# Neighbour sums from two 32-bit parts and a 32-bit mask, and a new order at four places

### Which function is being tuned?

```python
xp = einsum('bnd,do->bno', relu(layernorm(x)), W_proj)          # 8 heads x 32
scores = leaky_relu(a_src[:, :, :, None] + a_dst[:, :, None, :] + b_att, 0.2)
att = softmax(where(A > 0, scores, NEG_INF), axis=-1)
x = x + relu(einsum('bhij,bhjk->bhik', att, xh))
h = relu(layernorm(x))
# the second layer: 4 heads of 128, elu, then 1 head of 256
mask = (adj > 0) | eye(N)
h = elu(gat_layer(h, mask, W1, att_src1, att_dst1, b1, concat=True))
x = x + gat_layer(h, mask, W2, att_src2, att_dst2, b2, concat=False)
```

### Which lines change?

The values of V0[..., 1, :] are also held as two rounded 32-bit parts, U_high (ScalarE) and U_low (VectorE), and the transposed mask is also written as rounded 32-bit numbers, in the upper half of the tile GT, which is idle at that time. `all_lows` multiplies these instead of the byte mask and the three 16-bit parts. The 16-bit parts stay for `sums0`, which now waits for them by itself. Four places have a new order: the steps around the last head on ScalarE and VectorE, `top_c` and `differences_c` ahead of `outputs0(na, 1)` with `spread_top_c` ahead of `project0(nx, 0)`, and `bounds("b")` and the last `final` ahead of `rest` and `low_part`.

```diff
@@ -113,6 +113,8 @@
         LOW = sb("LOW", [P, NB, H0, 2, C0], BF16)
         HI, MID = upper_halves(v0_store), upper_halves(rest_store)
         PARTS = (HI, MID, LOW[:])
+        U_high = sb("U_high", [P, NB, H0, C0], F32R)
+        U_low = sb("U_low", [P, NB, H0, C0], F32R)
         rows_w = {"a": sb("rows_w0", [P, KB, LO + H0]), "b": sb("rows_w1", [P, KB, LO + H1])}
         cols_w = sb("cols_w2", [P, FB, 2])
         rows_w_high = sb("rows_w1_high", [P, KB, LO + H1], F32R)
@@ -151,6 +153,7 @@
         Hn = {"a": XN, "b": y_store[:, 0:NB * D].rearrange("p (b d) -> p b d", b=NB)}
 
         GT = [sb("GT_high", [P, FB, N], F32R), sb("GT_low", [P, FB, N], F32R)]
+        MASKR = [g[:, KB + half] for g in GT for half in range(NB // 2)]
         HT_a = sb("HT_a", [P, KB, N])
         HT_b = [g[:, 0:KB] for g in GT]
         heads = {"a": H0, "b": H1}
@@ -236,6 +239,8 @@
         s_u = signal("u_done", 2)
         s_rest = [signal(f"rest_done{half}") for half in range(2)]
         s_lo = signal("low_part", 2)
+        s_uh = signal("unscaled_high", 2)
+        s_ul = signal("unscaled_low", 2)
         s_lows = signal("lows_done", H0)
         s_glows = signal("glows_done", H0)
         s_sums = signal("sums_done", H0)
@@ -445,6 +450,8 @@
             def mask_transposed(n):
                 for half, (bk, use) in enumerate(((a_m, 5), (a_g, 1))):
                     act.wait_ge(bk.full.sem, bk.full.after(n, use))
+                    act.activation(GT[half][:, KB:FB, :],
+                                   bk.t[:].bitcast(BF16).rearrange("p (b i) -> p b i", b=2), ACT.Copy)
                     act.activation(MASKT[:, 2 * half:2 * half + 2, :],
                                    bk.t[:].bitcast(BF16).rearrange("p (b i) -> p b i", b=2),
                                    ACT.Copy, scale=F8_ONE).then_inc(bk.free.sem, 1)
@@ -492,6 +499,15 @@
 
                 act.wait_ge(b_m.free.sem, b_m.free.after(n, 3 + h))
                 act.activation(GT[0][:, h, :], EL[h % 2], ACT.Copy).then_inc(s_eh.sem, 1)
+
+            def unscaled_high(n, half):
+                act.wait_ge(s_den["a"].sem, s_den["a"].after(n, 1))
+                act.wait_ge(a_o[half].free.sem, a_o[half].free.after(n, 1))
+                if started(n) and half == 0:
+                    for bk in a_o:
+                        act.wait_ge(bk.full.sem, bk.full.after(n - 1, 3))
+                act.activation(U_high[:, 2 * half:2 * half + 2], V0[:, 2 * half:2 * half + 2, :, 1, :],
+                               ACT.Copy).then_inc(s_uh.sem, 1)
 
             def column_exps(n):
                 act.wait_ge(s_sd.sem, s_sd.after(n, 1))
@@ -528,18 +544,19 @@
                     if A:
                         head_sums(na, h + 1)
                         signs(na, h + 3)
+                    if NX and h == H1 - 1:
+                        h_transposed("a", nx, 0, a_m, 1)
                     if Bt and h >= 1:
                         elu_high(nb, h - 1)
                     if NX and h == 2:
                         normalize("a", nx, X[px], (2, 3))
                 if NX:
-                    h_transposed("a", nx, 0, a_m, 1)
-                if NX:
                     h_transposed("a", nx, 1, a_m, 2)
+                if A:
+                    signs(na, 7)
                 if Bt:
                     elu_exp(nb, 3)
                 if A:
-                    signs(na, 7)
                     head_sums(na, 5)
                     head_sums(na, 6)
                     head_sums(na, 7)
@@ -551,6 +568,7 @@
                         values2(nb, b)
                 if NX:
                     mask_transposed(nx)
+                    unscaled_high(nx, 0)
                 if A:
                     normalize("b", na, X1[pa], range(NB))
                 if NX:
@@ -558,6 +576,8 @@
                 if A:
                     h_transposed("b", na, 0, b_o[0], 1)
                     h_transposed("b", na, 1, b_o[1], 1)
+                if NX:
+                    unscaled_high(nx, 1)
 
             joints(joint)
 
@@ -723,6 +743,12 @@
 
                 dve.wait_ge(s_eh.sem, s_eh.after(n, h + 1))
                 dve.tensor_tensor(GT[1][:, h, :], EL[h % 2], GT[0][:, h, :].bitcast(F32), ALU.subtract).then_inc(s_gt.sem, 1)
+
+            def unscaled_low(n, half):
+
+                dve.wait_ge(s_uh.sem, s_uh.after(n, half + 1))
+                dve.tensor_tensor(U_low[:, 2 * half:2 * half + 2], V0[:, 2 * half:2 * half + 2, :, 1, :],
+                                  U_high[:, 2 * half:2 * half + 2].bitcast(F32), ALU.subtract).then_inc(s_ul.sem, 1)
 
             def h_low(n, k, bk):
 
@@ -887,9 +913,10 @@
                     outputs0(na, 0)
                 if Bt:
                     elu_low(nb, 2)
+                if A:
+                    weights_a(na, 7)
+                if Bt:
                     elu(nb, 3)
-                if A:
-                    weights_a(na, 7)
                 if NX:
                     if not started(nx):
                         fold("a", 0)
@@ -897,11 +924,11 @@
                     bounds("a", nx, a_m, 3)
                 if NX:
                     mask(nx)
-                if A:
-                    outputs0(na, 1)
                 if Bt:
                     top_c(nb)
                     differences_c(nb)
+                if A:
+                    outputs0(na, 1)
                 if NX:
                     scalars("a", nx, a_m, 4, None)
                 if Bt:
@@ -927,14 +954,16 @@
                     h_low(na, 0, b_o[0])
                     h_low(na, 1, b_o[1])
                 if NX:
+                    unscaled_low(nx, 0)
+                    unscaled_low(nx, 1)
                     scaled_values0(nx, 1)
+                if A:
+                    bounds("b", na, b_m, 1)
+                if Bt:
+                    final(nb, (3,))
+                if NX:
                     rest(nx)
                     low_part(nx)
-                if A:
-                    bounds("b", na, b_m, 1)
-                if Bt:
-                    final(nb, (3,))
-                if NX:
                     gate_low("a", nx)
                     diagonal(nx)
 
@@ -1069,15 +1098,14 @@
                 if blocks[0] == 0:
                     pe.wait_ge(a_m.free.sem, a_m.free.after(n, 5))
                     pe.wait_ge(a_g.free.sem, a_g.free.after(n, 1))
-                    pe.wait_ge(s_lo.sem, s_lo.after(n, 2))
+                    pe.wait_ge(s_ul.sem, s_ul.after(n, 2))
                 for b in blocks:
                     bk = a_o[b % 2]
                     claim(bk, n, 1 + b // 2)
-                    pe.ldweights(identb[:], tile_position=(0, 0))
                     for j in range(NB):
-                        for k in range(3):
-                            ins = pe.matmul(bk.t[:, 0:H0 * C0], MASKT[:, j, b * P:(b + 1) * P].bitcast(F8), PARTS[k][:, j, :, 1, :],
-                                            start=(j == 0 and k == 0), stop=(j == NB - 1 and k == 2))
+                        for k, part in enumerate((U_high, U_low)):
+                            ins = pe.matmul(bk.t[:, 0:H0 * C0], MASKR[j][:, b * P:(b + 1) * P], part[:, j],
+                                            start=(j == 0 and k == 0), stop=(j == NB - 1 and k == 1))
                     ins.then_inc(bk.full.sem, 1)
 
             def sums0(n, h):
@@ -1085,6 +1113,8 @@
                 bk = a_o[h % 2]
                 claim(bk, n, 3 + h // 2)
                 pe.wait_ge(s_w["a"].sem, s_w["a"].after(n, h + 1))
+                if h == 0:
+                    pe.wait_ge(s_lo.sem, s_lo.after(n, 2))
                 pe.ldweights(identb[:], tile_position=(0, 0))
                 for b in range(NB):
                     at = b * 2 * C0
@@ -1194,11 +1224,10 @@
                         project2(nb, b)
                 if NX:
                     transpose_scalars("a", nx, a_m, 3, a_m, 3)
+                if Bt:
+                    spread_top_c(nb)
                 if NX:
                     project0(nx, 0)
-                if Bt:
-                    spread_top_c(nb)
-                if NX:
                     project0(nx, 1)
                 if Bt:
                     spread_gate_c(nb)
```

More of the change, by code:

```diff
@@ L889, in joint @@
                     elu_low(nb, 2)
-                    elu(nb, 3)
                 if A:
                     weights_a(na, 7)
+                if Bt:
+                    elu(nb, 3)
                 if NX:
@@ L929, in joint @@
                 if NX:
+                    unscaled_low(nx, 0)
+                    unscaled_low(nx, 1)
                     scaled_values0(nx, 1)
-                    rest(nx)
-                    low_part(nx)
                 if A:
@@ L937, in joint @@
                 if NX:
+                    rest(nx)
+                    low_part(nx)
                     gate_low("a", nx)
@@ L1196, in joint @@
                     transpose_scalars("a", nx, a_m, 3, a_m, 3)
-                if NX:
-                    project0(nx, 0)
                 if Bt:
```

(1 more changed line is left out.)

### What did one profiled run look like?

How to read it: one execution, slowest core, us unless ns; L and a number is a source line. 1 busy time by engine, 2 the same in 40 slices (tenths; PEclk the granted TensorE clock), 3 DMA queues, 4 the chain that set the end, 5 groups by cost and what they waited for, 6 DMA issues and landing times.

```text
span 1232.7 us, 30486 instructions
## 1 busy us (share of the span) xinstructions
PE 1131.1 (92%) x12272; PEld 975.9 (79%) x12464; DVE 951.6 (77%) x2217; ACT 706.4 (57%) x1330; POOL 470.8 (38%) x559
## 2 busy tenths in 40 slices
PE   4668999999999999999999999999999999999876
PEld 2456879788887989888787978888797888878665
DVE  4477878796978879696887879698787969788472
ACT  3546657475575747566565756666574755756210
POOL 2333433443442444444343443434334434423200
PEclk9878999999999999999999999999999999999897
DMA  5010010111110011111001011100101110000000
GB/s 183 19 35 3 18 51 19 36 36 36 35 36 18 20 35 36 35 36 36 18 20 52 19 36 36 36 26 13 50 20 35 36 36 18 3 18 2 5 15 17
DMA packets 27962, 37.99 MB, mean 31 GB/s; under 512 B 1456, under 2 KB 18992, under 8 KB 27824
## 3 DMA queue, kind: packets, MB, share of 16 engines
q1 hardware_dynamic: 27824, 36.05, 9.1%
HBM read 27.66 MB, written 8.39 MB: 29 GB/s over the span
## 4 chain that ended last, share of the span: by engine, by line
PE 69%; DVE 14%; ACT 8%; issue 7%; POOL 1%; DMA 1%; POOLq 0%; ACTq 0%; DVEq 0%
PE b_banks L1109 13%; PE a_o L1093 13%; PE b_banks L1121 9%; PE a_o L1079 7%; PE b_banks L983 4%; PE b_banks L984 4%; PE b_banks L985 4%; DVE weights L771 4%; ACT SIGN L469 3%; PE b_banks L1130 2%; PE a_g L1054 2%; PE a_o L1002 2%; PE b_banks L1054 2%; DVE y_store L716 1%; PE b_banks L975 1%
## 5 line engine op out<-in xcount | busy, mean ns | idle before, releaser
L469 ACT ACTIVATE SIGN<-a_g,NEGR 128x512 int8<-128x512 f32 x512 | 310.0, 695 | 23.8 <-PE a_g L1054 23.8
L1109 PE MATMUL b_banks<-V,weights 128*128 128x129 f32 x2048 | 239.1, 275 | 0.8 <-DVE V L742 0.8
L1109 PEld LDWEIGHTS b_banks<-V,weights 128*128 128x128 f32 x2048 | 237.3, 192 | 3.0 <-issue 1.2
L1093 PE MATMUL a_o<-v_store,HIGH 128*128 128x66 bf16 x2048 | 206.8, 195 | 15.7 <-DVE HIGH L754 15.7
L1093 PE MATMUL a_o<-rest_store,HIGH 128*128 128x66 bf16 x2048 | 206.4, 195 | 0.0
L1093 PE MATMUL a_o<-LOW,HIGH 128*128 128x66 bf16 x2048 | 205.9, 194 | 0.0
L1093 PEld LDWEIGHTS a_o<-LOW,HIGH 128*128 128x128 fp8e4 x2048 | 192.9, 98 | 0.0
L1093 PEld LDWEIGHTS a_o<-rest_store,HIGH 128*128 128x128 fp8e4 x2048 | 192.6, 97 | 0.0
L1093 PEld LDWEIGHTS a_o<-v_store,HIGH 128*128 128x128 fp8e4 x2048 | 191.5, 97 | 0.0
L771 DVE SCALAR_TENSOR_TENSOR weights<-b_banks,SC_b,MASK 128x512 f32<-128x512 f32 x256 | 173.9, 739 | 0.6
L1121 PE MATMUL b_banks<-V,weights 128*128 128x257 f32 x512 | 124.4, 392 | 9.2 <-DVE weights L771 9.2
(11 more groups left out here) (168 smaller groups left out, 2460.7 us busy)
## 6 DMA issues: line engine op xcount, KB each, us to landing
ADJ<-in_adj_dram SPq DMA_DIRECT2D x16, 1024.0 KB, 5.4
X<-in_x_dram SPq DMA_DIRECT2D x16, 512.0 KB, 3.9
out_dram<-OUT SPq DMA_DIRECT2D x16, 512.0 KB, 3.0
V<-in_L_gnn_W_dram SPq DMA_DIRECT2D x2, 512.0 KB, 8.3
WP<-in_L_gnn_W_proj_dram SPq DMA_DIRECT2D x1, 256.0 KB
weights<-in_L_gnn_W_att_dram SPq DMA_DIRECT2D x1, 256.0 KB
weights<-in_L_gnn_att_dst_dram SPq DMA_DIRECT2D x1, 256.0 KB, 8.8
weights<-in_L_gnn_att_src_dram SPq DMA_DIRECT2D x1, 256.0 KB, 8.8
```

The source lines that it names most:

```text
L469: ins = act.activation(SIGN[h % 2][:, b, :], a_g.t[:], ACT.Sign, bias=NEGR[:, b, h:h + 1])
L1093: ins = pe.matmul(bk.t[:, at:at + 2 * C0], HIGH[h % 2][:, j, b * P:(b + 1) * P].bitcast(F8), PARTS[k][:, j, h], start=(j == 0 and k == 0), ...
L1109: ins = pe.matmul(bk.t[:, at:at + F1 + 1], W[(p + h) % 2][:, j, b * P:(b + 1) * P], V1[:, j, h, :], start=(j == 0), stop=(j == NB - 1))
```

### What were the times without the change?

| | us |
|---|---|
| median of 3 runs | 1236.52 (1235.32 to 1239.7) |
| profiled execution | 1234.78, span 1232.7 |
| TensorE matmuls busy | 1131.1 (92%) |
| VectorE busy | 951.6 (77%) |
| ScalarE busy | 706.4 (57%) |
| GpSimd busy | 470.8 (38%) |
| `all_lows` matmuls in the chain that ended last | 7% of the span |
| granted TensorE clock, mean | 0.973 of full speed |

### What did the forecast say?

TensorE and VectorE, both nearly full in the heads, were taken to bound the kernel mid-run. Gains of 0.5 + 0.8 = 1.3 us per batch, times 16, made 21 us, giving 1215 us, range 1193 to 1236.

### Faster or slower?

New time over old: 1.0183, so slower.

The kernel became slower. It took 1261.42 us (median of 4 runs, 1258.25 to 1263.3), against 1238.11 us for the kernel before in the same comparison; the ratio is 1.0183 (95% interval 1.0146 to 1.022).

What follows compares the result with a forecast made beforehand.

Steps and rivals of the forecast that it cites:

- cheaper neighbour sums: TensorE's sums over all neighbours: 2.4 us less per batch from 32 faster matmuls, of which only 0.5 us was counted.
- earlier spread of the top score: Spread no longer behind a 0.87 us projection, so the 2.74 us of weights for the last sums start about 0.8 us earlier.
- the subtraction of the gates: Small VectorE subtraction that the first spread needs, said to be held up by the second parts for the heads.
- VectorE's 1.5 us of new subtractions: Two subtractions per batch ahead of the first head, each the size of a 0.77 us multiplication; VectorE's chain about even.
- 1.45 us wait for the signs: VectorE's wait ahead of the first head, taken to absorb the 1.5 us of added subtractions.
- the swaps around the last head: Order changes around the last head, taken as nothing: the signs come sooner, the last ELU later.
- The strongest way to the other side: Added VectorE and ScalarE work and later gates delay every first head by 1.3 us more than the gains: 1250 us.

### Why was the prediction wrong?

The prediction was 1215 us, from two gains a pass: 0.5 us from cheaper neighbour sums and 0.8 us from an earlier spread of the top score. The kernel took 1261.42 us, against 1238.11 us before. The range was missed on its far side, and the sign was wrong too.

**The main cause.** VectorE's OR of the diagonal into the mask grew from 0.36 to 2.43 us in 14 of 16 passes, because it now starts just after GpSimd's 2.37 us addition into OUT and is held until that ends. With only that addition moved to a later place on GpSimd, the changed kernel took 1217.03 us: 44 us less. The OR itself accounts for 29 us (34.7 us in all, 5.7 before). TensorE felt it twice: it stood still for 25.6 us less with the addition moved (140.4 to 114.8 us), and the same matmuls were busy for 17.9 us less (1118.9 to 1101.0 us), mostly since more of them ran at full speed. In the changed kernel TensorE stood still about 3.5 us a pass ahead of the gates, then was granted half speed for 3 us or more. Worked out from the mean clock, 2 x (1 - 0.949) x 1259 = 128 us were at the lower level; with the addition moved it was 2 x (1 - 0.974) x 1216 = 63 us, and 67 us in the kernel before. Up to 6.5 of the 44 us may be the better place of the addition, for that is what the same move gave in the kernel before, where the two never met.

**How the reorder made it.** The sum of the prediction had no term for the move of the second layer's bounds and the last `final` (the step that finishes the output) ahead of the second and third parts of the values. It said of it only that the subtraction of the gates now stands behind the second parts. That is the step that failed: the move was treated as a matter of VectorE's own queue, and the duration of every instruction behind it, the OR's too, as fixed. But the last `final` releases a store, the store releases the addition 3.0 us later, and the new order put 2.5 us of other work between that `final` and the OR. With just this order put back, the kernel took 1240.09 us and the OR 0.36 us.

**Which instructions were held.** The OR (two inputs in SBUF) took 2.43 us for 0.36; with the OR moved away, a copy from SBUF to SBUF took 1.90 us for 0.18. A copy that reads PSUM ran beside the same addition in 0.31 us, for 0.30 in the other runs. The Trainium skill, page "SBUF — State Buffer", section "Who interferes with whom", says that a VectorE instruction with two inputs in SBUF contends with a GpSimd instruction that reads SBUF, and that one in a two-port mode contends with GpSimd, over ports that both use; the one that issues second "fully blocks". It lists copies among the instructions that can enter a two-port mode. The runs here agree: the addition reads SBUF, and it had started 0.17 us before the OR and 0.51 us before the copy. They show the holding and whom it hits; that ports are its reason is the page's statement.

**The sums of the neighbours: right pace, wrong worth.** Twelve products in 1.56 us became eight in 1.0 us, as forecast. The forecast counted 0.5 us a pass as gain, on the ground that VectorE's 1.5 us of new subtractions fall into its 1.45 us wait for the signs. They stand ahead of the second layer's bounds too, and that wait lies behind the bounds, so it is no slack for them. With the 32-bit sums alone, in the old order, the kernel took 1255.05 us, 15 us more than the kernel before; TensorE waited 27.3 us in all for the row factors that ScalarE makes from those bounds, where it had waited 0.2 us. TensorE was busy for 22.6 us less, but idle for 41.0 us more. That this wait is the largest part of the new idle time is read from the trace; it was not isolated by a run of its own.

**The top score and the last head: right size.** Forecast were 0.8 us a pass, 13 us, for the spread of the top score, and nothing for the swaps around the last head. Those three reorders together are worth 15 us (1255.05 with none of them, 1240.09 with all three). Which of them it is was not tried, but the traces fit the forecast. In a pass near the middle, from the end of the second layer's last projection to the start of the last sums, it is 6.57 us without the three reorders and 5.74 us with them. The other waits of TensorE roughly cancel: those for the first layer's transposed input and for the masked signs fell from 24.9 to 11.4 us in all, and one for GpSimd's low part of the second layer's input rose from 4.0 to 15.8 us. With the three reorders there is a second meeting, which stayed in the fastest run: the last head's AND of signs and mask takes 1.7 us for 0.68 in 15 of 16 passes, with GpSimd's addition into X started 0.5 us ahead of it. Without them, in a pass near the middle, a step of the last ELU stood there and took 1.00 us for 0.4. What this costs was not tried.

**The strongest way to the other side** was named as the added VectorE and ScalarE work with the first gates behind the second parts, with 1250 us. The side was right and the mechanism mostly was not: with the first gates put ahead of the second parts, the kernel took 1262.74 us, no better than 1261.42. The added work did cost 15 us in the old order, but at the second layer's bounds; in the new order, with the addition out of the way, the kernel with all the added work took 1217.03 us.

**The products did not lower the clock by themselves.** With all of them in place and the addition moved, the granted clock was 0.974, that of the kernel before 0.973.

Put together, in the order in which the runs add them: the 32-bit sums +15 us, three reorders -15 us, bounds ahead of the second parts -23 us when the OR meets nothing (1240.09 to 1217.03, of which up to 6.5 us may be the addition's better place), and the meeting +44 us. These terms hold only in that order: the bounds' wait that the -23 us took away was made by the sums, since the kernel before has 0.2 us of it. What the sums or that reorder are worth by themselves in the new order was not tried. The sum of the forecast is close to 1217 us, the time without the meeting, but that is partly luck: the reorder that was counted as nothing is the largest gain, and the sums that were counted as a gain cost 15 us until it was made.

### What carries over to other kernels?

When an instruction is moved on VectorE, list what it releases on the other engines and through a store, add that path's length (3.0 us here), and look at what VectorE will be running when GpSimd's work starts: here an instruction of 0.2 to 0.4 us that met a 2.4 us GpSimd instruction cost about 2 us more, and moving the victim may only pick the next one (1244 us), where moving the GpSimd instruction to an idle spot settles it (1217 us). A wait in an engine's own queue is slack only for what stands behind the work that needs it: the 1.45 us wait of VectorE was behind the bounds that TensorE was about to need. And a new idle spell of TensorE should be priced at more than its length where the rows show the granted clock falling after it.

### What did the runs show of the hardware?

- A VectorE instruction that started after a GpSimd addition was not slowed in proportion but held until the addition ended: 2.43 us for 0.36 (OR, 16-bit, two SBUF inputs), 1.90 us for 0.18 (copy of 16 elements a row, SBUF to SBUF), and, beside a 1.66 us addition, 1.69 us for 0.68 (AND, two SBUF inputs). A copy from PSUM took 0.31 us beside the 2.37 us addition, 0.30 without it.
- The addition itself took 2.37 us with or without the meeting, so its row gives no hint of it. Only VectorE's row does, by the distance of its shortest duration from its median (359 and 2428 ns).
- Two stops of TensorE, the second of about 2.3 us, were followed by some 3 us at 0.50 of full speed (up to 7 us in other passes), in which eight products took 1.76 us instead of 1.0 us.
- Products of rounded 32-bit numbers, 264 columns wide, follow each other after 0.12 us at full speed, no slower than the 0.13 us of the 16-bit ones with a one-byte mask (12 in 1.56 us).
